# A graph layer with top-p attention: rows pipelined apart, and the attention tile turned by block transposes and 2 KB transfers

### What is the reference?

```python
h = maximum(layernorm(x), 0)
R = S + eye(N);  R = R / R.sum(-1)              # S is adj
Z = 0;  Xf = Xa = h
for n in range(2):
    q = Xa @ W1.T @ W2.T;  k = Xa @ W3.T         # 64 wide
    probs = softmax(q @ k.T)                     # 4096 x 4096
    # keep, in each row, the largest entries until their sum reaches 0.9
    A = probs * (cumsum_sorted - sorted < 0.9 (back in place))
    A = A / maximum(A.sum(-1), 1e-12)
    Xf = R @ Xf
    Xa = A @ Xa
    Z = Z + Xf @ U1[n].T + Xa @ U2[n].T
out = x + layernorm(h + Z) * g + b
```

### What does the change do?

The kernel is rewritten around three things.

- The adjacency products of all 64 rows (32 tiles, two steps) are cut into 512 pieces, and each body is given pieces by a table, no longer those of its own tile. For the second step, the adjacency product reads XB, the first step's result already multiplied by u1, and what it gives goes into z without a projection.
- M is no longer transposed on TensorE. VectorE transposes the kept tile in blocks of 32x32, in place of each block, writing with a step of 16 elements, and 32 transfers of 32 rows of 2 KB move the blocks between partitions into AT. The stationary operand is then read from AT with a step of 16 elements (64 bytes).
- The one-column chains of the threshold search and the layer norm's root are on GpSimd; the first step has two pairs of ScalarE passes and the second has three. There are three buffers E; the kept entries overwrite E. All bodies are unrolled.

```diff
-    RING = 4
+    RING = 6
-        def sweep(eng, body):
-            for n in range(STEPS):
-                for t in (-1, 0, 1, 2, 3):
-                    body(n, t, t % 2, (t + 1) // 2)
-                with eng.Fori(2, NT // 2 - 1) as i:
-                    body(n, 2 * i, 0, i)
-                    body(n, 2 * i + 1, 1, i + 1)
...
+            for n in range(STEPS):
+                for b in range(FIRST_BODY, LAST_BODY + 1):
+                    body(n, b)
+            def turn(G, h):                       # SyncE
+                sp.wait_ge(turned, 2 * G + h + 1)
+                if G > 0:
+                    sp.wait_ge(attn_read, 2 * (G - 1) + h + 1)
+                for a in range(4):
+                    for r in range(4):
+                        sp.dma_start(AT[32 * a:32 * a + 32, h * HALF + r * 512:h * HALF + (r + 1) * 512],
+                                     M[32 * r:32 * r + 32, h * HALF + a * 512:h * HALF + (a + 1) * 512]
+                                     ).then_inc(at_in[h][G % 2], 16)
...
-                    for b in range(8):            # TensorE
-                        jt = 8 * q + b
-                        last = nc.tensor.transpose(psT_all[:, b * P:(b + 1) * P],
-                                                   M[(par + 1) % 2][:, jt * P:(jt + 1) * P], ident[:])
-                    for jt in range(8 * q + b0, 8 * q + b1):
-                        last = nc.tensor.matmul(psA[:, 0:D], AT[:, jt * P:(jt + 1) * P], XA[:, jt, 0:D], ...)
+            lhs = AT[:, :].rearrange("p (h m j) -> p h j m", h=2, j=CH)
+                for j in range(CH):
+                    jt = h * CH + j
+                    last = nc.tensor.matmul(psA[:, 0:D], lhs[:, h, j], XA[:, jt, 0:D], ...)
+            def body(n, b):                       # TensorE
+                j = first_piece[n, b]
+                a = places(n, b)
+                if tile(b + 2):
+                    logits(n, b + 2, 2)
+                    logits(n, b + 2, 3)
+                adjacency(j, a[0])
+                adjacency(j + a[0], a[1])
+                if n == 0 and has_event(b - 1):
+                    project(b - 1)
+                if tile(b - 1):
+                    attention(n, b - 1, 0)
+                if tile(b + 3):
...
+                    logits(n, b + 3, 0)
+                    logits(n, b + 3, 1)
+                if tile(b - 1):
+                    attention(n, b - 1, 1)
+                adjacency(j + a[0] + a[1], a[2])
+                if n == 0 and has_event(b):
+                    turn_posts(b)
+                adjacency(j + a[0] + a[1] + a[2], a[3])
...
-                        nc.scalar.copy(AT[:, q * 1024:(q + 1) * 1024], psT_all).then_inc(at_ready, 1)
...
+            turned_to = M[:, :].rearrange("p (h a r j) -> p h j a r", h=2, a=4, j=CH)   # VectorE
+            def turn(G, h):
+                V.transpose(turned_to[:, h], E[G % 3][:, h * HALF:(h + 1) * HALF].rearrange(
+                    "p (j a r) -> p j a r", j=CH, a=4)).then_inc(turned, 1)
...
+                if tile(b):
+                    if G > 0:
+                        v.wait_ge(at_in[0][(G - 1) % 2], 256 * ((G - 1) // 2 + 1))
...
+                    list_below(G, 0)
```

More of the change, by code:

```diff
@@ L17 @@
 LN_EPS = 1e-5
-EVALS = 3
 SEGS = 16
@@ L61, in adj_preln_kernel @@
     W = D + 1
-    assert 3 * NEWTON == 2 * ROUNDS - 1
-    assert D == 256 and A == 64 and NT == 32 and STEPS == 2 and NLC == 4
+    HALF = N // 2
+    CH = NT // 2
+    ZR = 8
+    assert D == 256 and A == 64 and NT == 32 and NLC == 4
     with ExitStack() as ctx:
@@ L110, in adj_preln_kernel, with four @@
         flag_b = sb("flag_b", [P, 32])
[L112 to L128, removed]
+        def four(name, w=1):
+            t = sb(name, [P, 4, w])
+            return [t[:, i, :] for i in range(4)]
+        cmin = four("cmin", NLC)
+        negmax = four("negmax")
+        total = four("total")
+        target = four("target")
+        rtotal = four("rtotal")
+        thr = four("thr")
+        rsum = four("rsum")
+        ssum = four("ssum")
+        frac = four("frac", 4)
+        power = four("power", 4)
+        spread = four("spread")
+        kept = [four("kept0"), four("kept1")]
+        al = four("al")
         small = sb("small", [P, 32])
-        (cnt, gm, dz0, dz1, dd, hh, tt, below, below2, top8, estar, bad, tie, openr, take, res, gab, ylim,
-         al0, al1, rs, one, pbias, anext, restie) = [small[:, i:i + 1] for i in range(25)]
+        (gm, dd, hh, tt, below, below2, top8, estar, ekeep, bad, tie, openr, take, res, gab, ylim,
+         al0, one, anext, restie) = [small[:, i:i + 1] for i in range(20)]
+        pbias = [small[:, 20 + i:21 + i] for i in range(2)]
         anyf = small[:, 28:32]
-        dz = small[:, 2:4]
+        walk = sb("walk", [P, 8])
+        w_count, w_mass, w_z0, w_z1, w_step, w_few = [walk[:, i:i + 1] for i in range(6)]
+        w_z = walk[:, 2:4]
+        slope = sb("slope", [P, 2])
+        rs = sb("rs", [P, NT])
         mv = sb("mv", [P, NT, 2])
@@ L175, in adj_preln_kernel @@
         guess_ready = sem("guess_ready")
[L176 to L181, removed]
+        sums_ready = [sem(f"sums_ready{i}") for i in range(3)]
+        fracs_ready = [sem(f"fracs_ready{i}") for i in range(3)]
+        powers_ready = [sem(f"powers_ready{i}") for i in range(3)]
+        step_ready = [sem(f"step_ready{i}") for i in range(2)]
+        thr_ready = sem("thr_ready")
+        turned = sem("turned")
+        al_ready = sem("al_ready")
+        attn_read = sem("attn_read")
         adj_used = sem("adj_used")
@@ L214, in group, with tile, places, row @@
             return slice(g * GR * P, (g + 1) * GR * P)
-        def sweep(eng, body):
-            for n in range(STEPS):
-                for t in (-1, 0, 1, 2, 3):
-                    body(n, t, t % 2, (t + 1) // 2)
-                with eng.Fori(2, NT // 2 - 1) as i:
-                    body(n, 2 * i, 0, i)
-                    body(n, 2 * i + 1, 1, i + 1)
[L227 to L232, removed]
+        FIRST_BODY, LAST_BODY = -3, NT + 1
+        def tile(t):
+            return 0 <= t < NT
+        def places(n, b):
+            if n == 0:
+                if b < -2 or b == NT + 1:
+                    return (0, 0, 0, 0)
+                if b == -2:
+                    return (0, 0, 2, 2)
+                if b < NT - 2:
+                    return (2, 2, 2, 2)
+                if b == NT - 2:
+                    return (2, 2, 0, 0)
+                if b == NT - 1:
+                    return (0, 0, 2, 2)
+                return (2, 2, 0, 0)
+            if b == -3:
+                return (4, 0, 0, 0)
+            if b <= 0:
+                return (0, 4, 2, 2)
+            if b < NT - 4:
+                return (2, 2, 2, 2)
+            if b == NT - 4:
+                return (2, 2, 0, 0)
+            return (0, 0, 0, 0)
+        first_piece = {}
+        row_of = {}
+        count = 0
+        for n in range(STEPS):
+            for b in range(FIRST_BODY, LAST_BODY + 1):
+                first_piece[n, b] = count
+                at_row_end = count + sum(places(n, b)[:2])
+                if sum(places(n, b)[:2]) and at_row_end % NPC == 0:
+                    row_of[n, b] = at_row_end // NPC - 1
+                count += sum(places(n, b))
+        PIECES = count
+        assert PIECES == 2 * NT * NPC and len(row_of) == 2 * NT
+        def row(n, b):
+            return row_of.get((n, b))
+        def event(b):
+            return b + 1
+        def has_event(b):
+            return -1 <= b <= NT
+        def tiles_before(b):
+            return min(max(b - 1, 0), NT)
         @block.sync
@@ new lines, in _, with pieces @@
+            issued = 0
+            def pieces(limit):
+                nonlocal issued
+                while issued < min(limit, PIECES):
+                    g, i = divmod(issued, NPC)
+                    if issued >= RING:
+                        sp.wait_ge(adj_used, issued - RING + 1)
+                    sp.dma_start(adj[:, issued % RING, :],
+                                 adj_d[g % NT, :, i * PJ * P:(i + 1) * PJ * P]).then_inc(adj_in[issued % RING], 16)
+                    issued += 1
@@ L259, in body @@
[L259 to L263, removed]
+                for part, hold in ((0, M), (1, E[2])):
+                    sp.dma_start(q_s[0, g * GR:(g + 1) * GR, :, part, :].rearrange("t p n -> p t n"),
+                                 hold[:, group(g)].rearrange("p (t n) -> p t n", t=GR)).then_inc(q_stored, 16)
+            sp.wait_ge(q_stored, 32 * NG)
@@ new lines, in body @@
+            def body(n, b):
+                G = n * NT + b
+                if n == 0 and b == -3:
+                    load_q(0, 0)
+                    load_q(0, 1)
+                pieces(first_piece[n, b] + RING)
+                if tile(b - 1):
+                    turn(G - 1, 0)
+                    turn(G - 1, 1)
+                if n == 1 and b == -3:
+                    sp.wait_ge(kq_stored, 32 * NT)
```

(267 more changed lines are left out.)

704 lines of the change are left out of this document (270 added, 434 removed).

### Where does the old version spend its time?

How to read it: one execution, slowest core, us unless ns; L and a number is a source line. 1 busy time by engine, 2 the same in 40 slices (tenths; PEclk the granted TensorE clock), 3 DMA queues, 4 the chain that set the end, 5 groups by cost and what they waited for, 6 DMA issues and landing times.

```text
span 3050.0 us, 43916 instructions
## 1 busy us (share of the span) xinstructions
PE 2575.2 (84%) x12548; PEld 2188.3 (72%) x12548; DVE 2302.3 (75%) x8120; ACT 2112.5 (69%) x1617; POOL 69.2 (2%) x102
## 2 busy tenths in 40 slices
PE   5299999999999999999549999896896989696968
PEld 3178787887787887788448777775785777575757
DVE  5578777787777877775278877778778788878883
ACT  3778777878777777774377777774775777575751
POOL 0000000000000000000000000000000000000000
PEclk8599999999999999999779999998998999898989
DMA  3022211222211222213311221211221121111111
GB/s 95 15 64 67 67 59 56 66 69 66 67 58 56 68 70 63 67 60 115 101 33 52 66 68 53 66 51 36 66 62 40 59 62 52 50 51 52 57 48 51
DMA packets 137266, 184.66 MB, mean 61 GB/s; under 512 B 14400, under 2 KB 69504, under 8 KB 136960
## 3 DMA queue, kind: packets, MB, share of 16 engines
q1 hardware_dynamic: 136960, 181.95, 19.9%
HBM read 160.92 MB, written 20.97 MB: 60 GB/s over the span
## 4 chain that ended last, share of the span: by engine, by line
PE 31%; DVE 29%; issue 20%; ACT 11%; DVEq 8%; DMA 0%; ACTq 0%; POOL 0%; SPq 0%; POOLq 0%
PE psA L450 14%; PE psR L421 7%; ACT sink L536 7%; DVEq L604 7%; DVE cand L745 4%; PE psT L438 3%; DVE M L833 3%; ACT sink L541 3%; DVE E L934 3%; PE psL L388 2%; PE psL L389 2%; DVE order L755 2%; DVE M L735 2%; DVE E L880 1%; DVE cand L760 1%
## 5 line engine op out<-in xcount | busy, mean ns | idle before, releaser
L450 PE MATMUL psA<-XA,AT 128*128 128x256 f32 x4096 | 936.0, 384 | 0.2 <-ACT AT L552 0.2
L450 PEld LDWEIGHTS psA<-XA,AT 128*128 128x128 f32 x4096 | 784.0, 193 | 114.6 <-ACT AT L552 0.6
L536 ACT ACTIVATE sink<-E,thr 128x4096 uint8<-128x4096 f32 x192 | 712.1, 3709 | 129.8 <-DVE thr L726 68.3
L541 ACT ACTIVATE sink<-E,thr 128x4096 uint8<-128x4096 f32 x192 | 712.1, 3709 | 13.9
L421 PE MATMUL psR<-XF,adj 128*128 128x257 f32 x2048 | 475.4, 382 | 0.0
L421 PE MATMUL psR<-XA,adj 128*128 128x257 f32 x2048 | 474.2, 381 | 0.0
L388 PE MATMUL psL<-KH,qt 128*128 128x512 f32 x512 | 233.7, 456 | 266.0 <-DVE E L934 241.5
L934 DVE TENSOR_SCALAR_CACHE_REDUCE E<-psL 128x1024 f32<-128x1024 f32 x256 | 309.2, 1219 | 172.4 <-PE psL L389 88.2
L421 PEld LDWEIGHTS psR<-XF,adj 128*128 128x128 f32 x2048 | 385.1, 192 | 53.9
L421 PEld LDWEIGHTS psR<-XA,adj 128*128 128x128 f32 x2048 | 380.8, 191 | 51.3
L438 PE MATMUL psT<-ident,M 128*128 128x128 f32 x2048 | 278.4, 281 | 134.8 <-ACT AT L552 134.8
(11 more groups left out here) (155 smaller groups left out, 1955.0 us busy)
## 6 DMA issues: line engine op xcount, KB each, us to landing
adj<-adj_dram SPq DMA_DIRECT2D x512, 256.0 KB, 2.9
XF<-x_dram SPq DMA_DIRECT2D x4, 1024.0 KB, 9.5
qt<-q_s SPq DMA_DIRECT2D x64, 64.0 KB, 2.0
xa_s<-xa_t SPq DMA_DIRECT2D x32, 128.0 KB, 2.9
z_s<-z_t SPq DMA_DIRECT2D x32, 128.0 KB, 1.7
XA<-xa_s SPq DMA_DIRECT2D x1, 4096.0 KB, 14.7
x_t<-x_dram SPq DMA_DIRECT2D x32, 128.0 KB, 2.1
z_t<-z_s SPq DMA_DIRECT2D x32, 128.0 KB, 2.2
```

The costliest lines, as they stand in the source:

```text
L450: last = nc.tensor.matmul(psA[:, 0:D], AT[:, jt * P:(jt + 1) * P], XA[:, jt, 0:D], start=(jt == 0), stop=(jt == NT - 1))
L536: nc.scalar.activation(sink[:], E[p][:], ACT.Relu, bias=thr[p], scale=-1.0, accum_out=rsum[p])
L541: nc.scalar.activation(sink[:], E[p][:], ACT.Sign, bias=thr[p], scale=-1.0, accum_out=ssum[p]).then_inc(sums_ready, 1)
```

### What were the times without the change?

| what | before |
|---|---|
| time, median of 3 (lowest, highest) | 3050.53 us (3046.42, 3050.71) |
| the profiled execution: its time, its span | 3051.82 us, 3050.0 us |
| TensorE matmul / VectorE / ScalarE / GpSimd busy | 84% / 75% / 69% / 2% |
| mean share of the 16 DMA engines | 20% |
| instructions | 43916 |

### What did the forecast say?

It took TensorE to bound the first step and VectorE, about 43 us a tile, to lead the second. 3050 less 145 (VectorE), less 30 (filling and draining), plus 15 (transfers): 2890 us, 2730 to 3140 in 8 of 10 cases.

### Faster or slower?

Slower: a run takes 11.6% more time than it did.

The changed kernel takes 3402.09 us (median; 3401.42 to 3402.57) where the kernel before takes 3050.19 us measured beside it: a ratio of 1.1157, 95% interval 1.1137 to 1.1176, so 352 us slower.

What follows compares the result with a forecast made beforehand.

Steps and rivals of the forecast that it cites:

- 32 transfers at about 0.47 us, 7.5 us for a half, 8.5 us of other work, a wait of 1 us.: Moving the block-transposed tile: transfers issued one behind another nearly hide behind VectorE's other work; a 1 us wait may be left.
- 15 us had been put down: Term for the transfers of the turned tile, added to the forecast total: plus 15 us.
- The block transposes priced like a 2.35 us pass.: VectorE's two added 128x2048 block transposes, priced like the threshold pass: 4.7 us together, an estimate.
- VectorE's interval falls from 43 to 38.5 us.: Second step: small search operations go to GpSimd, transposes come, the loop's gap goes; 32 times 4.5, 145 us gained.
- The first step at 40 us a tile, as now.: First step, taken as bound by TensorE: 40 us a tile unchanged, a small gain eaten by new waits.
- Filling and draining between the steps should cost some 30 us less.: Change between the steps: rows of the second step's adjacency product start early, some 30 us saved.
- The way to the other side: Slower case: loads past 290 ns cost 5 us a tile, transposes at twice the price 4.7 us; 3150 us; slower 0.25.

### Why was the prediction wrong?

The kernel became 352 us slower, and the main cause is the way the turned tile travels. VectorE writes the transposed tile into M, and 32 transfers of 64 KB, issued one behind another on one queue at 0.63 us each, must empty M before VectorE may write the next list into it. From the first half's transpose to the second half's list pass that is 3.6 + 20.2 + 1.4 us, and with 18.6 us of search and keep behind it the interval of a tile is 43.8 us. With the tile sent in ten transfers, at twice the bytes, the kernel took 3077.1 us, 325 us less. The second cause is the search: with its third pass dropped in the first step, six tiles there ran it twice, at 36 us each. With that pass and the constants that belong to it put back the kernel took 3197.0 us, 205 us less. With both, it took 2865.0 us, 185 us faster than the kernel before. So the rest of the rewrite gains, and the two cost 537 us together: -185 + 537 = 352.

- **"32 transfers at about 0.47 us, 7.5 us for a half, 8.5 us of other work, a wait of 1 us."** This is the step that failed most, and the term is the price of one transfer. It was read from a load out of DRAM; a transfer from M to AT took 0.63 us. A half then takes 10.1 us and 1.4 us to land, beside 9.2 us of other work of VectorE, and both halves 21.6 us beside 18.3 (the first wait among them): the waits were 2.3 and 3.2 us a tile, 396 us in all, where 15 us had been put down. At 0.47 us the same sum leaves almost no wait (an estimate from these rows: 8.9 us beside 9.2, then 16.4 beside 16.1).
- **"The block transposes priced like a 2.35 us pass."** They took 3.66 us. Written without their 16-element step they take 2.31 us, so the price was that of another access pattern. On the chain only the first of the two counts, 1.35 us a tile.
- **"VectorE's interval falls from 43 to 38.5 us."** It was 44.2 us in the first step and 44.5 in the second. Without the wait for M, and with the slow transposes still in it, it is 39.1 and 39.7 us. The gain of moving the small operations to GpSimd, and of the loop's gaps, was there: 43 less 39.7, and the 7.3 us of transposes on top, make about 11 us a tile, where the prediction's numbers imply 9. The transfers took it.
- **"The first step at 40 us a tile, as now."** It was 41.6 us before (mean of its ordinary tiles). With both causes away it ran at 39.2 us; in the changed kernel at 44.2 us, and six tiles at 80.6 us. The pass dropped from the first step stands in no term of the prediction: its cost was put at nothing, without a reason. The kernel before has one tile in 64 that runs the search twice; the changed one has seven.
- **"Filling and draining between the steps should cost some 30 us less."** From the last keep pass of the first step to the first list pass of the second it took 105.8 us, where it had taken 95.5: 10 us more. In its last 13.6 us VectorE waits for the threshold from GpSimd.
- **The way to the other side** was a slower load of the stationary operand and slower transposes, 3150 us. The side was right, the reason mostly not. The load did pass the 290 ns that had been named, 304 ns for 193, but the attention product did not get 5 us longer: 32 matmuls take 7.22 us where they took 7.08 us, 0.3 us a tile. The transposes cost 1.35 us a tile on the chain, some 85 us over 64 tiles, an estimate. Both are still in the kernel that took 2865.0 us.

The two rows, of the kernel before and of the changed one, that show the last point (start us, us):

```profile
2226.54 7.08 PE L450 MATMUL psA<-XA,AT 128*128 128x256 f32 x32
```

```profile
948.10 7.22 PE L604 MATMUL psA<-XA,AT 128*128 128x256 f32 x32
```

That the kernel with both causes away (2865.0 us) lies near the forecast of 2890 us is in part luck: the transposes and the change between the steps came out dearer than forecast, the rest of VectorE's work and the first step cheaper.

The Trainium skill, page "SBUF — State Buffer", section "Door 1: The DMA port swizzle", says that SBUF has lines of 16 bytes, and that each access which crosses to a new line pays a penalty. The trace agrees, with a step of 64 bytes, for VectorE's writes (3.66 against 2.31 us) and for the loads (304 against 193 ns). What the longer loads cost this kernel is another thing: the matmuls beside them take 0.3 us more a tile.

### What carries over to other kernels?

Add up a chain that passes through a queue to its last consumer, all transfers of the chain at their price in the queue, and compare it with the work beside it; a buffer that is both written by an engine and emptied by many transfers needs few transfers (here ten for 32 gave 325 us); a second copy of M might do as well, and was not tried. Where a pass is dropped from a search with a fallback, price the fallback by its own interval (here 36 us) and ask how often it will run, even when the engine that loses the pass is idle. An engine moved off the critical path gives its time only if the next chain is shorter than the old one: here it was 43.8 us against about 43.

### What did the runs show of the hardware?

In these runs a transfer's time in its queue did not go by its bytes: 0.63 us for 64 KB in 32 rows inside SBUF, 0.61 us for 256 KB in 128 rows from DRAM, and 0.5 us for each of four 256 KB loads of the adjacency. The way over DRAM doubled the turned tile's bytes, and from 700 to 1100 us the core moved 175 GB/s at a DMA share of 0.61, where it had moved 109. VectorE's list pass took 2.35 us as before. It was not free: a transfer into AT took 6.9 us from issue to landing, in place of 2.0, and TensorE waited 280 us for AT over the whole execution, in place of 156. Ordinary tiles became shorter all the same.

The wait of VectorE came back on TensorE a second time, through its clock. In the changed kernel TensorE stood idle for 5.6 us before the logits of the tile shown here (3.5 to 5.9 us at most ordinary tiles of the first step, about 9.3 us in the second), and the logits behind that ran at the lower of the two levels, with a granted clock of 0.50. The timeline of TensorE, and the window of that stretch:

```profile
933.44 0.79 PE L564 MATMUL psL<-K,qt 128*128 128x512 f32 x1 [5.63 <-DVE E L1069]
934.03 0.63 PE L565 MATMUL psL<-K,qt 128*128 128x512 f32 x1
...
936.57 0.40 PE L565 MATMUL psL<-K,qt 128*128 128x512 f32 x1
```

```profile
933.40:936.20 2.80, 2.76 (x7) 2.18 (x8) 2.80 (x3) 0.00 (x0) 0.55 (x2) 0.50 0.42 105
```

A matmul of 512 columns takes 0.63 us there, and 0.40 us three microseconds later. This fell on work that VectorE needed next, though at this tile VectorE had the second transpose to do meanwhile and did not wait.
